# The last sample's weighing and turning put ahead of the next stage's norm and turning, at two stage boundaries

## The edit

At the end of attention stages 2 and 6, the group stage's opening step now comes after the last attention step. The first group's second half is split: its statistics stay in step 7, its application moves into step 8 behind the last sample's `normalise`; `group_transpose` moves behind `transpose_out`, and `group_copy` behind the copy of the weighed heads. The norm of samples 4 and 5, which is all that is left in DVE's opening step, moves behind the last sample's sum.

```diff
@@ ln_ahead (stage 2), and the same in attention_dve's step for stage 6
-            if then in GROUPED and b >= NB - 2:
-                group_norm(dve, then, 0, 0, b - (NB - 2))
+            if then in GROUPED and b == NB - 2:
+                group_norm(dve, then, 0, 0, 0)
+            if then in GROUPED and b == NB - 1:
+                group_stats(dve, then, 0, 1)
@@ attention_pe, step
                     turn_probs(b, 1)
+                if b == NB and st + 1 in GROUPED:
+                    group_transpose(pe, st + 1, 0, 0)
                 if exists(b - 1):
                     project_out(b - 1, o)
@@ attention_act, step
                     act.copy(headT[:, :], ps[:, 7, :]).then_inc(S["hT_ready"], 1)
+                if b == NB and st + 1 in GROUPED:
+                    group_copy(act, st + 1, 0, 0, S["hid_done" if a == 1 else "lg_done"], 0)
@@ attention_dve, step
                     normalise(b - 1, o)
+                if b == NB and st + 1 in GROUPED:
+                    group_apply(dve, st + 1, 0, 0, 1)
@@ group_norm, split
         def group_norm(dve, st, g, s, half):
 
+            group_stats(dve, st, g, half)
+            group_apply(dve, st, g, s, half)
+
+        def group_stats(dve, st, g, half):
             for i in range(2):
                 ln_stats(dve, st, GROUP * g + 2 * half + i, i)
+
+        def group_apply(dve, st, g, s, half):
             for i in range(2):
@@ the group stages' steps, on PE and (group_copy) on ACT
-                if group_exists(g + 1):
+                if g >= 0 and group_exists(g + 1):
                     group_transpose(pe, st, g + 1, 1 - s)
@@ run
-                    if st != 3:
+                    if st != 3 and next_stage(st) not in GROUPED:
 
                         steps[next_stage(st)](-1, 1)
                 steps[st](NG if st in GROUPED else NB, 0)
+                if st + 1 in GROUPED:
+                    steps[st + 1](-1, 1)
```

More of the change, by code:

```diff
@@ L1184, in step @@
                         ln_apply(dve, st, b + 2, s, xn[:, s, :])
-                    if exists(b) and b >= NB - 2:
-                        group_norm(dve, 7, 0, 0, b - (NB - 2))
+                    if b == NB - 2:
+                        group_norm(dve, 7, 0, 0, 0)
+                    if b == NB - 1:
+                        group_stats(dve, 7, 0, 1)
                 if beside:
```

## The program it belongs to

```python
x = x + jnp.tanh(g_xattn[1]) * _L1_xattn_ref(_layernorm(x, axis=-1), ctx_1024, ctx_1024, ...)
x = x + jnp.tanh(g_ffn[1]) * _L1_ffn_ref(_layernorm(x, axis=-1), ...)     # 256 -> F, gelu, F -> 256
...
x = x + jnp.tanh(g_xattn[3]) * _L3_xattn_ref(_layernorm(x, axis=-1), ctx_1024, ctx_1024, ...)
x = x + jnp.tanh(g_ffn[3]) * _L3_ffn_ref(_layernorm(x, axis=-1), ...)     # 32 experts

def _L3_ffn_ref(x, gate_w, gate_b, w1, w2):
    logits = jnp.einsum('bsd,ed->bse', x, gate_w) + gate_b
    probs = jax.nn.softmax(logits, axis=-2)
    vals_t, idx_t = jax.lax.top_k(probs.transpose(0, 2, 1), K)   # K = 8 tokens for each expert
    ...
    merged = jnp.einsum('bked,bke->bed', tok, vals)
    h = jnp.einsum('bei,eih->beh', jnp.concatenate([merged, ones], -1), w1)
    h = jax.nn.gelu(h, approximate=False)
    o = jnp.einsum('bej,ejo->beo', jnp.concatenate([h, ones], -1), w2)
    ...
```

## Where the time went without the edit

| what | value |
|---|---|
| time, median of 3 runs (lowest to highest) | 755.35 us (753.28 to 776.24) |
| the profiled execution's own time | 755.98 us |
| its span, slowest core (cores: 740.4 to 754.2) | 754.2 us |
| PE busy | 626.8 us (83%) |
| DVE busy | 400.9 us (53%) |
| ACT busy | 277.6 us (37%) |
| 231.0 to 244.3 us (stage 2 to 3): PE busy, mean granted clock | 7.76 us of 13.30, 0.58 |
| 558.0 to 571.0 us (stage 6 to 7): PE busy, mean granted clock | 7.55 us of 13.00, 0.74 |
| share of the chain that ended last: PE, DMA, DVE | 49%, 17%, 13% |

### One profiled run, no edit

The page is one execution under the profiler, slowest core; times in us unless marked ns, Lnnn a source line. Parts: engine busy times, 40 slices in busy tenths (PEclk is TensorE's granted clock), DMA queues, the critical chain, the costliest instruction groups (busy, mean ns, idle before and its releaser), DMA issues.

```text
span 754.2 us, 16176 instructions; the slowest of 8 cores (740.4 to 754.2 us)
## 1 busy us (share of the span) xinstructions
PE 626.8 (83%) x6506; PEld 452.2 (60%) x6506; DVE 400.9 (53%) x941; ACT 277.6 (37%) x521; POOL 245.1 (32%) x347
## 2 busy tenths in 40 slices
PE   5999996898986999889998979989966995566665
PEld 5777774686864567778776767777844432222223
DVE  2778882587784220667775857877663141111112
ACT  1445542245542312454544434564631321111110
POOL 2165447313943411343334423221022431111111
PEclk9999996599995999999999999999996897865658
DMA  8970000000030000000000008800006899999981
GB/s 228 303 265 3 1 2 0 1 2 1 1 113 1 0 1 0 1 3 2 2 3 1 3 2 262 298 1 3 1 2 226 259 338 350 349 349 341 341 313 63
DMA packets 12074, 83.66 MB, mean 111 GB/s; under 512 B 3392, under 2 KB 4800, under 8 KB 7360
## 3 DMA queue, kind: packets, MB, share of 16 engines
q1 hardware_dynamic: 8128, 80.65, 31.3%
q0 software_dynamic: 2560, 1.06, 0.6%
q10 hardware_dynamic: 1312, 0.92, 0.5%
HBM read 79.99 MB, written 1.05 MB: 107 GB/s over the span
## 4 chain that ended last, share of the span: by engine, by line
PE 49%; DMA 17%; DVE 13%; issue 12%; ACT 4%; POOL 4%; SPq 0%; DVEq 0%; POOLq 0%; ACTq 0%
DMA weights_early<-in_experts 9%; DMA expert_slot<-in_experts 6%; PE ps L1295 4%; PE ps L1815 4%; PE ps L864 4%; PE ps L1826 4%; PE ps L928 3%; PE ps L936 3%; DVE nm L1140 3%; PE ps L977 2%; PE ps L2028 2%; PE ps L2047 2%; PE ps L1241 2%; ACT wide L1440 2%; DVE probs L1145 2%
## 5 line engine op out<-in xcount | busy, mean ns | idle before, releaser
L2129 DVE COPY o_part<-ps 128x256 f32<-128x256 f32 x32 | 13.6, 425 | 116.2 <-PE ps L2047 109.2
L1996 POOL DMA_DIRECT2D o_all<-o_part x64 | 32.1, 506 | 122.2 <-DVE o_part L2129 121.9
L1140 DVE TENSOR_REDUCE nm<-ps 128x8 f32<-128x1024 f32 x48 | 58.6, 1220 | 17.9 <-PE ps L928 17.7
L928 PEld LDWEIGHTS ps<-kT,qm 32*128 32x128 f32 x768 | 48.2, 192 | 21.2 <-issue 21.2
L300 POOL TENSOR_TENSOR veps<-mv,const 128x1 f32<-128x1 f32 x48 | 11.3, 235 | 150.5 <-DVE mv L295 143.4
L1145 DVE TENSOR_TENSOR probs<-ps,nm 128x1024 f32<-128x1024 f32 x48 | 58.8, 1225 | 1.6
L928 PE MATMUL ps<-kT,qm 32*128 32x128 f32 x768 | 57.5, 289 | 0.0
L936 PE MATMUL ps<-const,probs 128*128 128x128 f32 x384 | 52.7, 283 | 3.5 <-ACT probs L1051 3.4
L1051 ACT ACTIVATE probs<-probs 128x1024 f32<-128x1024 f32 x48 | 49.8, 1058 | 14.0 <-DVE probs L1145 13.9
L1102 ACT COPY probs<-ps 128x1024 f32<-128x1024 f32 x48 | 48.0, 1027 | 7.0 <-PE ps L936 6.6
L936 PEld LDWEIGHTS ps<-const,probs 128*128 128x128 f32 x384 | 45.4, 146 | 7.4 <-ACT probs L1051 6.0
(11 more groups left out here) (272 smaller groups left out, 1433.9 us busy)
## 6 DMA issues: line engine op xcount, KB each, us to landing
weights_early<-in_experts SPq DMA_DIRECT2D x12, 2048.0 KB, 26.9
expert_slot<-in_experts SPq DMA_DIRECT2D x8, 2048.0 KB, 42.6
wide<-in_experts SPq DMA_DIRECT2D x3, 2048.0 KB, 32.5
weights_mid<-in_experts SPq DMA_DIRECT2D x3, 2048.0 KB, 35.8
after_slot<-in_experts SPq DMA_DIRECT2D x3, 2048.0 KB, 38.9
groups_slot<-in_experts SPq DMA_DIRECT2D x3, 2048.0 KB, 42.6
weights_early<-in_weights SPq DMA_DIRECT2D x1, 2377.5 KB, 30.0
weights_early<-in_weights SPq DMA_DIRECT2D x1, 2180.0 KB, 18.1
```

Of the source, the lines that this page charges most:

```text
L928: last = pe.matmul(ps[:, g, j * P:(j + 1) * P], qm[rows, s, j % 2, j // 2, :], kT[rows, s, j // 2 % KEY_TILES[a], :], start=False, stop=Tr ...
L1140: dve.tensor_reduce(most, scores, AX.X, ALU.max).then_inc(S["max_done"], 1)
L1996: eng.dma_start(o_all[CT * t + e:CT * t + e + 1, :, :], o_part[CT * t:CT * t + NB, i:i + 1, :])\
```

## Expected

At both boundaries a serial ping-pong of short PE, ACT and DVE work, not a full engine, was taken as the bound; gains of 3.7 and 1.5 to 2 us, put at about 5.5 to 6, gave 749.5 us (744.5 to 755).

## Measured

Faster: a run takes 1.1% less time than it did.

The changed kernel took 748.06 us (median of 6 runs, 746.17 to 769.39). Against the kernel before the ratio is 0.9893, with a 95% interval of 0.9856 to 0.993: 8.1 us less of 755, between 5.3 and 10.9.

The account below looks back on a forecast made before the run.

Parts of the forecast that it names:

- the wait is filled, every piece keeps its duration: Stage 2 to 3: weighing sample 7 fills PE's 4.38 us wait at unchanged durations; wide product starts 3.7 us earlier, near 240.5.
- the strongest way to the other side: Second norm on the path costs more than earlier weighing gives, clock stays low into the wide product; kernel about 757 us.
- the second boundary gives 1.5 to 2 us: Stage 6 to 7: sample 7's sum near 566.5, moved norm adds about 2.8 us; second group's norm ends 1.5 to 2 us earlier.
- what is gained at the boundaries reaches the end in full: The experts' weight stream, which sets the end, starts at the first experts' completion and shifts in full; sum 5.5 to 6 us.

## Looking back

### Why the prediction was right in direction and wrong in size

**The main cause.** The changed kernel is 1.07% faster (ratio 0.9893, 0.9856 to 0.993), about 8 us, and the boundary from attention stage 2 to group stage 3 makes most of it: from sample 6's sum to the first product of the second matrix it takes 21.13 us in place of 28.95 (medians of 8 cores), 7.8 us less. With the new order at that boundary alone the kernel took 749.7 us and the stretch again 21.13 us. There are two causes of like size. PE no longer stands idle for 4.4 us until the group's norm is there; and its granted clock is at the higher level for the short pieces that follow: the weighing of sample 7 took 1.94 us on all eight cores before, and 1.08 us on seven of them after. With the old order kept and the wait filled with turnings of a constant, the stretch fell to 25.39 us: 3.6 us is the clock, and the 4.3 us from there to 21.13 is the order.

**Step: the wait is filled, every piece keeps its duration; 3.7 us at the first boundary.** This is the step that failed, by size: 7.8 us were measured, and the 3.6 us of the clock were not in the sum. The prediction took the weighing at 1.94 us, the turning at 1.97 and the projection at 2.08 from the trace of before and set them into the new order. Those were durations at the lower clock; in the new order they are 1.08, 1.09 and 1.03 us, and the wide product loses its slow beginning (14.78 for 15.86 us to the first product of the second matrix). The signs lay in the profile of before: the granted clock was 0.58 over that stretch, and the same weighing had taken half as long one sample earlier:

```profile
220.12 1.08 PE L950 MATMUL ps<-probs,v 128*32 128x128 f32 x32
```

Two smaller things went the same way. From the end of the weighing to the group's turning the prediction had 4.4 us, and it took 2.8 on core 5: the turning of the heads is faster by the clock (0.65 us for 1.11), and the group's turning needs only the two applications of the norm, 0.73 us together, beside which sample 7's result is turned out. And the last projection lies beside ACT's copy of the turned group, so it adds nothing of its own; the wide product starts 0.30 us behind it, when the copy is done.

The Trainium skill, in "TensorE: Matmul & The Clock Gate", Part 1, describes a gate that runs the array at 1.2 GHz when it has been idle and at 2.4 GHz when it has been busy, and warns of idle gaps between bursts of matmuls. The trace agrees at the first boundary: with an idle stretch of 3.58 us put back into the new order the weighing went from 1.08 to 1.94 us on six of eight cores, and with the old wait filled it went from 1.94 to 1.08 us on all eight.

**Step: the strongest way to the other side, a clock that stays low into the wide product.** The clock was named there as a danger, though the low clock was a cost of the old order, and the change took it away: on core 5 the granted clock is 1.00 from the end of sample 6's projection to the end of the wide product's first half.

**Step: the second boundary gives 1.5 to 2 us, because the norm of samples 4 and 5 now comes behind sample 7's sum.** The mechanism is right, and the number is right by luck. The prediction had the sum of sample 7 come 3.7 us earlier (566.5 for 570.22) and the moved norm cost 2.8; that leaves 0.9 us, not 1.5 to 2. Measured, from sample 6's sum in stage 6 to the first expert's output it takes 34.3 us for 36.1. The sum of sample 7 comes 12.39 us after that of sample 6 before and 7.12 after (5.3 us earlier, medians of 8 cores); the norm that moved behind it takes 2.75 us; and the second group's turning, for which PE had waited 5.49 us on core 5, ran at the lower clock, 1.97 us for 1.09. That is 5.3 - 2.75 - 0.9 = 1.6 us, near the 1.8 measured. With the new order at this boundary alone the stretch took 33.69 us and the kernel 753.59 us, a ratio of 0.9974 (0.996 to 0.9988).

**Step: what is gained at the boundaries reaches the end in full.** Not quite. The stretch from the last sum of stage 3 to the first of stage 6, where no instruction was changed, took 177.15 us for 174.19. In detail, on core 5, the entry to stage 6 (the same work in each kernel) took 29.20 us after and 25.90 before, between the same two sums into x. Engine totals by window, after:

```profile
434.70:463.90 29.20, 25.59 (x304) 19.28 (x303) 18.89 (x60) 9.30 (x21) 8.26 (x14) 0.88 0.60 187
```

and before:

```profile
445.10:471.00 25.90, 22.28 (x304) 17.04 (x304) 18.89 (x60) 9.32 (x21) 8.86 (x15) 1.00 0.59 189
```

DVE and ACT are busy for the same time; PE needs 3.3 us more, at a granted clock of 0.88 for 1.00. Over the cores of the six profiled executions this entry was long (27.5 to 29.2 us for 25.9) on 15 of the 24 cores with the new order at the first boundary (four with the whole change, five with the first boundary alone, six with the wait put back), and on one of the 24 with the old order there (before, second boundary alone, wait filled). So a part of the gain was given back through the clock, later, and it goes with the new order at the first boundary. Why the clock falls there was not settled.

The time from the first to the last expert's output was 145.8 us before and 147.0 to 147.6 in every other kernel, also in those that leave the second boundary as it was. The cores of the kernel before spread from 145.0 to 148.4 us, so this is not shown to come from the change.

**The sum.** The prediction's parts, 3.7 and 1.5 to 2, make 5.2 to 5.7 us; it put them at 5.5 to 6. Measured by the medians of one profiled execution each it is 7.8 + 1.8 - 3.0 - 1.2 = 5.4 us, and 8.1 us (5.3 to 10.9) by the timed runs. Of the rest, 2.1 us lie ahead of the first boundary, where the median core reached sample 6's sum at 227.2 us before and at 225.1 after; the cores of the kernel before spread there from 219.3 to 230.2 us. The time, 748.06 us, came 1.4 us below the 749.5 predicted, and that it came so near is luck: 4.1 us too little at the first boundary stand against losses of 3.0 and 1.2 us that the prediction didn't have.

### What to carry to other kernels

A duration of TensorE in a trace belongs to the clock that was granted there. Before such a duration is moved into a new order, read the granted clock of the stretch and look for the same operation at the other level; an idle gap in front of short pieces can cost more than its own length (here 2.5 us in the pieces behind it, for 3.3 us more of idle time). Where an engine waits in order for a slow chain, work that is already ready belongs in front of that wait; but a block that is moved out of a wait, where it cost nothing, can come to lie on the path, as the norm of samples 4 and 5 did with 2.75 us. And what is gained at one place has to be looked for at the end: 3.0 of the 7.8 us were gone again in a stretch that nobody had changed.

### What the hardware showed that was not expected

Keeping PE busy with work that nobody reads made the kernel faster: 20 turnings of a constant, 2.40 us on six cores and 3.44 on two, brought 3.6 us at the boundary (medians) and a ratio of 0.9961 (0.9931 to 0.999). Further, the clock costs came mostly in whole pieces, alike to a few hundredths over the cores: the stretch at the first boundary was 21.13 us on five of eight cores of the changed kernel and 25.39 or 25.40 on five of eight of the filled one, and the entry to stage 6 took 25.9, 27.5 or 29.1 us, with hardly a core between. And a fall of the clock could come with short gaps alone: at the second boundary of the changed kernel the group's turning ran at the lower level on four of eight cores behind gaps of 0.20 to 1.08 us.
